# Graph layer with residual layernorm: the last tile's loads and transposes in four lots, a drain behind GpSimd's last load, and all late roots on GpSimd

## The chip, the cores and the metric

The kernel runs on one core of one Trainium2 chip. The metric is the device time of one execution in microseconds (us), lower is better. Five engines work side by side, each through its own program in order: TensorE (PE, with its weight loads shown apart as PEld), VectorE (DVE), ScalarE (ACT), GpSimd (POOL) and SyncE (SP). They meet in semaphores: an instruction can wait until a semaphore has reached a value. Sixteen DMA engines move data between the chip's memory (HBM) and the on-chip buffer.

## The reference

```
h   = x @ W                         # x is 8192 x 64, W is 64 x 64
out = adj @ h + b                   # adj is 8192 x 8192, fp32, dense in memory: 268 MB
y   = x + out
result = (y - mean(y)) / sqrt(var(y) + 1e-5)     # over the 64 features of each row
```

All is fp32. adj is read once and takes nearly all of the traffic.

## The kernel before

**Tiles.** adj is cut into 64 tiles (n = 0 to 63) of 128 rows. A tile is loaded in four parts (s = 0 to 3), each 128 partitions by 2048 columns, into one of five ring slots. Each partition holds a quarter of a row of adj, so that VectorE's transposes of 32 by 32 blocks, done in place (`turn`), give what TensorE multiplies by h. Sixteen blocks (b) of four tiles each (t = n mod 4) are normalised together; LAST is block 15, tiles 60 to 63.

**Loads.** GpSimd issues every load as an indirect DMA: 248 parts of 1 MB for tiles 0 to 61 (`load_part`, line 509), then pieces for tiles 62 and 63 (line 570). These two tiles are cut by columns into lots: before, each has two lots of 1024 columns, and each lot is loaded as four pieces (one for each s) of 128 x 1024 fp32. The indices of the pieces are made early, by iotas at line 556.

**VectorE.** For each tile it waits for each part to land and turns it. Between the tiles stand, in a fixed order written by hand, the statistics of blocks (`row_stats`, `row_shift`) and of the last four tiles (`tile_moments`, `tile_rstd`, `tile_apply`). After the last part of tile 61 comes `row_shift(13)`, which waits for GpSimd's root of block 13; only behind it come the turns of tile 62. Each lot of tiles 62 and 63 is turned in four instructions of 128 x 1024, one for each s.

**GpSimd behind its last load.** `block_rstd(13)`, `block_rstd(14)`, which add epsilon and raise to the power -0.5, then for tiles 60 and 61 (t = 0, 1) the same root and a scale and shift. The roots for tiles 62 and 63 (t = 2, 3) are made on VectorE by `tile_rstd`: ten small instructions, an integer guess and three Newton steps.

**TensorE.** For tile 62 and 63 it waits until a whole lot is turned (`lot_turned`), then multiplies the lot's chunks of 32 columns. At chunk 8 of a tile's first lot it folds the sums of the tile before (`tile_to_rows`), for which ScalarE must have copied them (`sum_left`).

**ScalarE at the end** works in this order: sums of tile 61, `normalise(13)`, `tile_apply(0)`, `normalise(14)`, sums of tile 62, `tile_apply(1)`, sums of tile 63. `normalise(b)` waits for VectorE's `row_shift(b)`.

**SyncE** stores each block when it is normalised, and at the very end the last tiles one by one. When the programs of all engines have ended, each engine runs a drain that the program's end puts there (line 61 in the profile).

Of the kernel before, what the change touches and what calls it, by code (L numbers as in the profile page):

```python
# [5 lines left out]
def gnn_residual_layernorm(nc: bass.Bass, x: bass.AP, adj: bass.AP, w: bass.AP, bias: bass.AP, out: bass.AP):  # L6
# [9 lines left out]

    fp32 = mybir.dt.float32
    uint32 = mybir.dt.uint32
    int32 = mybir.dt.int32
    ENG = mybir.EngineType  # L20
    ALU = mybir.AluOpType
    ACT = mybir.ActivationFunctionType

    P = 128
    SQ = 32
# [6 lines left out]
    SPT = P // SQ  # L32
    TPB = ROWS // P
    TILES = N // P
# [5 lines left out]
    EPS = 1e-5  # L40
    LAST = BLOCKS - 1

    LOTS = {TILES - 2: (1024, 1024), TILES - 1: (1024, 1024)}
    END = TILES - len(LOTS)
    PAIRS = (TILES - 2 * TPB) // 2
    PAIRED = 2 * PAIRS
# [4 lines left out]
    HALF = TPB // 2  # L51
    TURN = 1024
    POOLED = 2
    STEPS = 3
    MAGIC = 0x5F3759DF - (1 << 31)
    assert len(BANKS) == PAIRS and VPT * 2 * 8 == SQ
    assert XP == 2 * SQ and CHUNKS == XP and 2 * QUAD >= XP * F
    assert all(sum(widths) == QUAD for widths in LOTS.values())
# [2 lines left out]
    with ctx:  # L61
        def sb(name, shape, dtype=fp32):
            return ctx.enter_context(nc.sbuf_tensor(name, shape, dtype))
# [4 lines left out]
        def sem(name):  # L68
            return ctx.enter_context(nc.semaphore(name))
# [21 lines left out]
        eps = sb("eps", [P, TPB])  # L91
        minus_half = sb("minus_half", [P, TPB])
        var_eps = sb("var_eps", [P, 2, TPB])
        half_var = sb("half_var", [P, 1])
        halved = sb("halved", [P, 1], int32)
        root = [sb(f"root{i}", [P, 1]) for i in range(STEPS + 1)]
        slope = sb("slope", [P, 1])
        late_stats = sb("late_stats", [P, TPB, 6])
        late_moments = sb("late_moments", [P, TPB, 2])
        late_var = sb("late_var", [P, TPB])  # L100
# [38 lines left out]
        normed_ready = sem("normed_ready")  # L139
        late_stats_ready = sem("late_stats_ready")  # L140
        late_moments_ready = sem("late_moments_ready")
        late_var_ready = sem("late_var_ready")
        late_rstd_ready = sem("late_rstd_ready")
        late_scaled_ready = sem("late_scaled_ready")
        late_shift_ready = sem("late_shift_ready")
        late_applied = sem("late_applied")
        root_ready = sem("root_ready")
        late_normed_ready = sem("late_normed_ready")
        last_stored = sem("last_stored")
        stored = [sem(f"stored{i}") for i in range(2)]  # L150
# [5 lines left out]
        def lots(n):  # L156

            at = 0
            for k, width in enumerate(LOTS[n]):
                yield k, at, width, ring[:, :, n % RING, at:at + width]  # L160
                at += width


        lot_turns = {}
        for n, widths in LOTS.items():
            for k, width in enumerate(widths):
                lot_turns[n, k] = max(lot_turns.values(), default=0) + SPT * width // TURN

        def wraps(i):

# [237 lines left out]
        @block.vector  # L408
        def _(dve):
            def row_stats(b):  # L410
                if b > 0:

                    dve.wait_ge(shift_ready, b)
                dve.wait_ge(rows_left, 2 * b + 2)
                for t in range(TPB):
                    last = nc.vector.bn_stats(stats[:, t, :], rows_sb[:, b % 2, t, :])  # L416
                last.then_inc(stats_ready, 1)
                dve.wait_ge(stats_ready, b + 1)
                for t in range(TPB):
                    last = nc.vector.bn_aggr(moments[:, t, :], stats[:, t, :])  # L420
                last.then_inc(moments_ready, 1)

            def row_shift(b):

                i = b % 2
                dve.wait_ge(rstd_ready, b + 1)
                if b >= 2:
                    dve.wait_ge(normed_ready, b - 1)
                nc.vector.scalar_tensor_tensor(shift[:, i, :], moments[:, :, 0], -1.0, rstd[:, i, :],  # L429
                                               ALU.mult, ALU.mult).then_inc(shift_ready, 1)  # L430

            def tile_moments(t):
                dve.wait_ge(late_rows_ready, t + 1)
                nc.vector.bn_stats(late_stats[:, t, :], late_ps[t][:, 0:F]).then_inc(late_stats_ready, 1)  # L434
                dve.wait_ge(late_stats_ready, t + 1)
                nc.vector.bn_aggr(late_moments[:, t, :], late_stats[:, t, :]).then_inc(late_moments_ready, 1)  # L436

            def tile_rstd(t):


                done = (t - POOLED) * (STEPS * 2 + 2)
                dve.wait_ge(late_moments_ready, t + 1)
                nc.vector.tensor_scalar(late_var[:, t:t + 1], late_moments[:, t, 1:2], EPS, None, ALU.add)
                nc.vector.tensor_scalar(half_var[:, :], late_moments[:, t, 1:2], EPS, 0.5,
                                        ALU.add, ALU.mult).then_inc(late_var_ready, 1)
                dve.wait_ge(late_var_ready, t - POOLED + 1)
                nc.vector.tensor_scalar(halved[:, :], late_var[:, t:t + 1].bitcast(int32), 1, None,
                                        ALU.logical_shift_right).then_inc(root_ready, 1)
                dve.wait_ge(root_ready, done + 1)
                nc.vector.tensor_scalar(root[0][:, :].bitcast(int32), halved[:, :], -1, MAGIC,  # L450
                                        ALU.mult, ALU.add).then_inc(root_ready, 1)
                for i in range(STEPS):
                    dve.wait_ge(root_ready, done + 2 + 2 * i)
                    nc.vector.tensor_scalar(slope[:, :], root[i][:, :], root[i][:, 0:1], half_var[:, 0:1],  # L454
                                            ALU.mult, ALU.mult).then_inc(root_ready, 1)
                    dve.wait_ge(root_ready, done + 3 + 2 * i)
                    to = late_rstd[:, t:t + 1] if i == STEPS - 1 else root[i + 1][:, :]
                    nc.vector.tensor_scalar(to, slope[:, :], 1.5, root[i][:, 0:1],  # L458
                                            ALU.subtract, ALU.mult).then_inc(root_ready, 1)

            def tile_apply(t):
                dve.wait_ge(root_ready, (t - POOLED + 1) * (STEPS * 2 + 2))
                nc.vector.tensor_scalar(late_normed[:, t, :], late_ps[t][:, 0:F], late_moments[:, t, 0:1],
                                        late_rstd[:, t:t + 1], ALU.subtract, ALU.mult).then_inc(late_normed_ready, 1)

            def turn(at):
                return nc.vector.transpose(at, at)  # L467

            for n in range(END):
                b, t = divmod(n, TPB)  # L470
                for s in range(SPT):
                    dve.wait_ge(part_landed[n % RING][s], (n // RING + 1) * 16)
                    turn(ring[:, s, n % RING, :].rearrange("p (c r) -> p c r", r=SQ)).then_inc(part_turned, 1)
                if t == 0 and b >= 2:
                    row_stats(b - 2)
                elif t == 2 and b >= 2 or n == END - 1:
                    row_shift(b - 2)
            for n in LOTS:
                for k, at, width, lot in lots(n):
                    subs = TURN // width  # L480
                    for s in range(0, SPT, subs):
                        for landed in lot_landed[n, k][s:s + subs]:
                            dve.wait_ge(landed, 16)
                        turn(lot[:, s:s + subs, :].rearrange("p s (c r) -> p s c r", r=SQ)).then_inc(lot_turned, 1)
                    if (n, k) == (END, 0):
                        row_stats(LAST - 1)
                        tile_moments(0)
                    elif (n, k) == (END, 1):
                        row_shift(LAST - 1)
                    elif (n, k) == (END + 1, 0):  # L490
                        tile_moments(1)
            tile_moments(2)
            tile_rstd(2)
            tile_apply(2)
            tile_moments(3)
            tile_rstd(3)
            tile_apply(3)

        @block.gpsimd
        def _(pool):  # L500
# [65 lines left out]
            for n in LOTS:  # L566
                pool.wait_ge(tile_done, done_with(n - RING))
                for k, at, width, place in lots(n):
                    for s in range(SPT):
                        pool.indirect_dma_start(  # L570
                            place[:, s, :], None, adj.rearrange("n (a w) -> (n a) w", w=width),
                            bass.IndirectOffsetOnAxis(ap=piece[:, lot, s:s + 1], axis=0),
                        ).then_inc(lot_landed[n, k][s], 16)
                    lot += 1
            block_rstd(LAST - 2)
            block_rstd(LAST - 1)
            for t in range(POOLED):
                pool.wait_ge(late_moments_ready, t + 1)
                pool.tensor_tensor(late_var[:, t:t + 1], late_moments[:, t, 1:2], eps[:, t:t + 1],
                                   ALU.add).then_inc(var_eps_ready, 1)  # L580
                pool.wait_ge(var_eps_ready, LAST + t + 1)
                pool.tensor_tensor(late_rstd[:, t:t + 1], late_var[:, t:t + 1], minus_half[:, t:t + 1],
                                   ALU.pow).then_inc(late_rstd_ready, 1)
                pool.wait_ge(late_rstd_ready, t + 1)
                pool.tensor_tensor(late_scaled[:, t:t + 1], late_moments[:, t, 0:1], late_rstd[:, t:t + 1],
                                   ALU.mult).then_inc(late_scaled_ready, 1)
# [28 lines left out]
```

## Time and profile before

| | us |
|---|---|
| median of 3 runs | 667.33 (666.96 to 668.46) |
| time of the profiled execution | 666.95 |
| its span, first to last instruction | 665.2 |
| mean granted TensorE clock | 0.931 of full speed |

The sum in the prediction is made on the profiled execution's own clock: times such as 634.22 are us from the start of its span. 1.75 us lie around the span (666.95 - 665.2), and the median of the runs is 0.38 us above this execution. In rows of the timeline the first number is the start, the second the time from the group's start to its end, x is the count; brackets hold the idle time before it and who ended it.

### The profile page before, as it was taken

Reading aid. Unit: us, or ns where it says so; the run is one execution under the profiler, and the core shown is the slowest. Engines: PE = TensorE matmul, PEld = TensorE weight load, DVE = VectorE, ACT = ScalarE, POOL = GpSimd, SP = SyncE. Lnnn points to the kernel's source line nnn. Section 1 sums busy time; section 2 is a strip of 40 time slices with the busy share of each in tenths; the row PEclk is TensorE's granted clock in tenths of the full one; section 3 lists DMA queues with packets and bytes.
Section 4 is the critical chain, followed back from the end, with each engine's and each line's share of the span. In section 5 each row is a group of like instructions: output and inputs, shape, how many; then the busy total and the mean of one; then the engine's idle time right before and its main releaser. Section 6 shows DMA issues by size and latency. Waiting matters only on the chain.

```text
span 665.2 us, 11691 instructions
## 1 busy us (share of the span) xinstructions
PE 556.1 (84%) x5184; PEld 421.3 (63%) x5184; DVE 606.2 (91%) x429; ACT 75.9 (11%) x205; POOL 275.3 (41%) x336
## 2 busy tenths in 40 slices
PE   4698688898788798788898878898888899799896
PEld 4587566566555476555575556565655566589896
DVE  2899999998999999999999999999999999999997
ACT  3400000001010100101001010100101001011120
POOL 7604443325443334542335442434533435437610
PEclk9989888998889989889988979988889979899898
DMA  8999999999999999999999999999999999999991
GB/s 350 424 422 420 420 421 420 421 420 422 422 420 423 422 423 421 424 422 422 421 422 423 421 423 423 423 421 423 422 422 422 421 424 422 423 419 420 418 407 67
DMA packets 41164, 273.07 MB, mean 411 GB/s; under 512 B 5296, under 2 KB 7216, under 8 KB 9264
## 3 DMA queue, kind: packets, MB, share of 16 engines
q0 software_dynamic: 38016, 268.45, 97.0%
q1 hardware_dynamic: 2880, 4.20, 1.8%
q8 instruction: 19, 0.31, 0.2%
q10 hardware_dynamic: 240, 0.03, 0.0%
q14 instruction: 9, 0.07, 0.0%
HBM read 270.57 MB, written 2.10 MB: 410 GB/s over the span
## 4 chain that ended last, share of the span: by engine, by line
DMA 41%; PE 38%; POOL 9%; DVE 8%; issue 4%; ACT 0%; POOLq 0%; DVEq 0%; ACTq 0%
DMA ring<-in_adj_dram,quarter 41%; PE acc L326 33%; POOL ring L509 9%; DVE ring L467 7%; PE acc L331 3%; PE rows_ps L346 1%; PE acc L339 1%; POOL quarter L503 0%; DVE slope L454 0%; ACT sum_t L279 0%; DVE stats L416 0%; DVE late_moments L436 0%; DVE late_stats L434 0%; DVE root L458 0%; PE late_ps L352 0%
## 5 line engine op out<-in xcount | busy, mean ns | idle before, releaser
L467 DVE STREAM_TRANSPOSE ring<-ring 128x2048 f32<-128x2048 f32 (+1 forms) x264 | 587.9, 2238 | 52.7 <-DMA ring<-in_adj_dram,quarter 49.9
L326 PE MATMUL acc<-ring,h 128*64 128x256 f32 x3584 | 451.6, 403 | 89.6 <-DVE ring L467 89.6
L326 PEld LDWEIGHTS acc<-ring,h 128*64 128x64 f32 x3584 | 310.4, 145 | 203.6 <-DVE ring L467 96.9
L509 POOL DMA_INDIRECT ring<-in_adj_dram,quarter x248 | 234.5, 945 | 347.8 <-PE acc L326 280.6
L331 PE MATMUL acc<-ring,h 128*64 128x128 f32 x1024 | 62.4, 278 | 3.8 <-DVE ring L467 2.7
L331 PEld LDWEIGHTS acc<-ring,h 128*64 128x64 f32 x1024 | 59.1, 140 | 5.1 <-issue 2.9
L263 ACT ACTIVATE sum_t<-acc,bias_col 128x256 f32<-128x256 f32 x22 | 10.4, 474 | 243.6 <-PE acc L326 243.6
L233 ACT COPY rows_sb<-rows_ps 128x128 f32<-128x128 f32 x30 | 8.0, 266 | 215.9 <-PE rows_ps L346 215.9
L339 PEld LDWEIGHTS acc<-x_t,ident 128*64 128x64 f32 x256 | 26.7, 178 | 7.1 <-issue 6.9
L339 PE MATMUL acc<-x_t,ident 128*64 (+1 forms) x256 | 27.3, 265 | 0.0
L346 PEld LDWEIGHTS rows_ps<-fold,half_sum 128*128 128x128 f32 x120 | 15.6, 190 | 10.7 <-issue 10.7
L241 ACT ACTIVATE normed<-rows_sb,shift,rstd 128x64 f32<-128x64 f32 x60 | 21.5, 428 | 0.7 <-DVE shift L429 0.7
L346 PE MATMUL rows_ps<-fold,half_sum 128*128 128x64 f32 x120 | 19.7, 287 | 0.0
L223 ACT COPY half_sum<-sum_t 128x256 f32<-128x256 f32 x30 | 19.4, 647 | 1.2
L304 PE MATMUL acc<-ident,ring 128*64 128x128 f32 x128 | 9.6, 318 | 9.2 <-DMA ring<-in_x_dram 9.2
L570 POOL DMA_INDIRECT ring<-in_adj_dram,piece x16 | 15.1, 945 | 4.9 <-issue 4.9
L536 POOL TENSOR_TENSOR rstd<-var_eps,minus_half 128x4 f32<-128x4 f32 x15 | 15.5, 1036 | 1.2
L304 PEld LDWEIGHTS acc<-ident,ring 128*64 128x64 f32 x128 | 8.9, 165 | 9.7 <-issue 9.2
L259 ACT ACTIVATE sum_t<-acc,bias_col 128x128 f32<-128x128 f32 x12 | 3.8, 364 | 61.2 <-PE acc L326 61.2
L416 DVE BATCH_NORM_STATS2 stats<-rows_sb 128x6 f32<-128x64 f32 x60 | 8.5, 202 | 1.3 <-ACT rows_sb L233 1.3
L533 POOL TENSOR_TENSOR var_eps<-moments,eps 128x4 f32<-128x4 f32 x15 | 3.2, 212 | 13.4 <-DVE moments L420 13.0
L314 PE MATMUL h_ps<-w,x_t 128*128 128x128 f32 x64 | 7.5, 278 | 1.0 <-ACT x_t L208 1.0
(43 smaller groups left out, 47.7 us busy)
## 6 DMA issues: line engine op xcount, KB each, us to landing
ring<-in_adj_dram,quarter POOLq DMA_INDIRECT x248, 17.6
ring<-in_x_dram SPq DMA_DIRECT2D x1, 2048.0 KB, 8.3
out_dram<-normed SPq DMA_DIRECT2D x15, 128.0 KB, 7.0
ring<-in_adj_dram,piece POOLq DMA_INDIRECT x16, 26.2
out_dram<-late_normed SPq DMA_DIRECT2D x4, 32.0 KB, 2.0
w<-in_L_gnn_W_dram ACTq DMA_DIRECT2D x2, 16.0 KB, 6.4
bias_col<-in_L_gnn_b_dram ACTq DMA_DIRECT2D x1, 0.2 KB
```

Source lines behind the costliest of these rows:

```text
L223: nc.scalar.copy(half_sum[:, :, :], sum_t[:, b % 2, :].rearrange("m (p t) -> m t p", t=TPB)[:, t:t + HALF, :]).then_inc(half_ready, 1)
L241: last = nc.scalar.activation(normed[:, b % 2, t, :], rows_sb[:, b % 2, t, :], ACT.Identity, bias=shift[:, b % 2, t:t + 1], scale=rstd[:, ...
L263: nc.scalar.activation(sum_t[:, b % 2, t * P:(t + 2) * P], bank(2 * i)[:, 0:2 * P], ACT.Identity, bias=bias_col[:, 0:1]).then_inc(sum_left, 2)
L304: last = nc.tensor.matmul(xt_ps[g % 2][e * F:(e + 1) * F, n * P:(n + 1) * P], x_sb[:, e * SQ + g * GROUP + n, :], ident[:, :], start=True, ...
L326: return nc.tensor.matmul(bank(2 * i)[e * F:(e + 1) * F, 0:2 * P], h[:, chunk, :], rows, start=(chunk < 2), stop=(chunk >= CHUNKS - 2))
L331: return nc.tensor.matmul(bank(n)[e * F:(e + 1) * F, 0:P], h[:, chunk, :], rows, start=(chunk < 2), stop=(chunk >= CHUNKS - 2))
L339: nc.tensor.matmul(at, ident[:, e * F:(e + 1) * F], x_t[:, bass.ds(v, VPT), a, :], start=False, stop=False)
L346: last = nc.tensor.matmul(rows_ps[:, t * F:(t + 1) * F], half_sum[:, t, :], fold[:, :], start=True, stop=True)
L467: return nc.vector.transpose(at, at)
L509: pool.indirect_dma_start(ring[:, s, n % RING, :], None, adj_quarters, bass.IndirectOffsetOnAxis(ap=quarter[:, j:j + 1], axis=0),).then_in ...
L536: pool.tensor_tensor(rstd[:, b % 2, :], var_eps[:, b % 2, :], minus_half[:, :], ALU.pow).then_inc(rstd_ready, 1)
L570: pool.indirect_dma_start(place[:, s, :], None, adj.rearrange("n (a w) -> (n a) w", w=width), bass.IndirectOffsetOnAxis(ap=piece[:, lot, s ...
```

## The change

Tile 63 is loaded and turned in four lots of 512 columns in place of two of 1024. Its loads become 16 pieces of 128 x 512 in place of 8 of 128 x 1024. Lots of 512 are turned two pieces to an instruction (128 x 2 x 512), but the last lot piece by piece (four instructions of 128 x 512).

GpSimd gets a drain behind its last load, ahead of `block_rstd(13)`. It then makes the roots of all four late tiles; for t = 2 and 3 it makes only the root, and VectorE's `tile_apply` waits for it. `tile_rstd` goes away.

VectorE's order at the end moves: `row_stats(14)` and `tile_moments(0)` from behind lot (62, 0) to behind lot (62, 1); `row_shift(14)` from behind (62, 1) to behind (63, 0), where `tile_moments(1)` stays; `tile_moments(2)` from behind the last lot to behind (63, 2).

```diff
-    LOTS = {TILES - 2: (1024, 1024), TILES - 1: (1024, 1024)}
+    LOTS = {TILES - 2: (1024, 1024), TILES - 1: (512, 512, 512, 512)}
...
+        def subs(n, k):
+            return 1 if (n, k) == (TILES - 1, len(LOTS[n]) - 1) else TURN // LOTS[n][k]
...
-                lot_turns[n, k] = max(lot_turns.values(), default=0) + SPT * width // TURN
+                lot_turns[n, k] = max(lot_turns.values(), default=0) + SPT // subs(n, k)
...
-            def tile_rstd(t):
...
             def tile_apply(t):
-                dve.wait_ge(root_ready, (t - POOLED + 1) * (STEPS * 2 + 2))
+                dve.wait_ge(late_rstd_ready, t + 1)
...
-                    subs = TURN // width
-                    for s in range(0, SPT, subs):
-                        for landed in lot_landed[n, k][s:s + subs]:
+                    for s in range(0, SPT, subs(n, k)):
+                        for landed in lot_landed[n, k][s:s + subs(n, k)]:
                             dve.wait_ge(landed, 16)
-                        turn(lot[:, s:s + subs, :].rearrange("p s (c r) -> p s c r", r=SQ)).then_inc(lot_turned, 1)
-                    if (n, k) == (END, 0):
+                        turn(lot[:, s:s + subs(n, k), :].rearrange("p s (c r) -> p s c r", r=SQ)).then_inc(lot_turned, 1)
+                    if (n, k) == (END, 1):
                         row_stats(LAST - 1)
                         tile_moments(0)
-                    elif (n, k) == (END, 1):
+                    elif (n, k) == (END + 1, 0):
                         row_shift(LAST - 1)
-                    elif (n, k) == (END + 1, 0):
                         tile_moments(1)
-            tile_moments(2)
-            tile_rstd(2)
+                    elif (n, k) == (END + 1, 2):
+                        tile_moments(2)
             tile_apply(2)
             tile_moments(3)
-            tile_rstd(3)
             tile_apply(3)
...
+            pool.drain()
             block_rstd(LAST - 2)
             block_rstd(LAST - 1)
-            for t in range(POOLED):
+            for t in range(TPB):
                 pool.wait_ge(late_moments_ready, t + 1)
...
+                if t >= POOLED:
+                    continue
```

## Rows read from the trace of the kernel before

**Rows 1.** The page: the span, and the DMA engines' busy tenths in 40 slices.
```profile
span 665.2 us, 11691 instructions
...
DMA  8999999999999999999999999999999999999991
```
**Rows 2.** The chain that ended last, its end: start, us, engine, work.
```profile
655.43 3.74 PE acc L331 x64
659.19 0.38 ACT sum_t L279
659.61 0.45 PE late_ps L352 x2
662.86 0.35 DVE late_normed L463
```
**Rows 3.** Timeline, GpSimd: first and last of the 16 piece loads, then block 13's root.
```profile
607.13 0.95 POOL L570 DMA_INDIRECT ring<-in_adj_dram,piece  x1 [0.30 <-issue]
...
625.88 0.94 POOL L570 DMA_INDIRECT ring<-in_adj_dram,piece  x1 [0.30 <-issue]
...
626.84 0.21 POOL L533 TENSOR_TENSOR var_eps<-moments,eps 128x4 f32<-128x4 f32 x1
627.13 1.03 POOL L536 TENSOR_TENSOR rstd<-var_eps,minus_half 128x4 f32<-128x4 f32 x1
```
**Rows 4.** Timeline, VectorE, from tile 61's last part to tile 63's first lot.
```profile
634.18 0.12 DVE L429 SCALAR_TENSOR_TENSOR shift<-moments,rstd 128x4 f32<-128x4 f32 x1
...
634.22 4.61 DVE L467 STREAM_TRANSPOSE ring<-ring 128x1024 f32<-128x1024 f32 x4
...
640.09 0.61 DVE L416 BATCH_NORM_STATS2 stats<-rows_sb 128x6 f32<-128x64 f32 x4 [1.26 <-ACT rows_sb L233]
...
641.36 4.59 DVE L467 STREAM_TRANSPOSE ring<-ring 128x1024 f32<-128x1024 f32 x4
```
**Rows 5.** Drains, by source line 61 (program's end) and 603 (its start).
```profile
L61 POOLq DRAIN  x1: 6523/6523/6523, 652.1 to 652.1; - x1
...
L603 POOLq DRAIN  x1: 169/169/169, 0.3 to 0.3; - x1
```
**Rows 6.** Line 570, the last piece alone: its issue, and its issue to landing.
```profile
L570 POOL DMA_INDIRECT ring<-in_adj_dram,piece x1: 942/942/942, 625.9 to 625.9; - x1
...
DMA to landing us min/median/max: 28.1/28.1/28.1
```
**Rows 7.** Groups by shape: loads and transposes (busy us, mean ns).
```profile
L467 DVE STREAM_TRANSPOSE ring<-ring 128x2048 f32<-128x2048 f32 x248 | 569.6, 2305 | 52.7 <-DMA ring<-in_adj_dram,quarter 49.9
...
L509 POOL DMA_INDIRECT ring<-in_adj_dram,quarter x248 | 234.5, 945 | 347.8 <-PE acc L326 280.6 <-issue 66.8 <-POOL quarter L503 0.3
```
**Rows 8.** DMA queues: 560 to 580 (8 KB rows), 634 to 644 (4 KB), 645 to 650 (stores).
```profile
q0 software_dynamic: 1158, 8.44, 101.2%
...
q0 software_dynamic: 1117, 4.08, 102.1%
...
q1 hardware_dynamic: 227, 0.18, 10.9%
```
**Rows 9.** Timeline, GpSimd's root for tile 61, and VectorE's statistics of tile 63.
```profile
650.68 0.18 DVE L436 BATCH_NORM_AGGREGATE late_moments<-late_stats 128x2 f32<-128x6 f32 x1
...
651.21 0.55 POOL L582 TENSOR_TENSOR late_rstd<-late_var,minus_half 128x1 f32<-128x1 f32 x1
...
660.08 0.23 DVE L434 BATCH_NORM_STATS2 late_stats<-late_ps 128x6 f32<-128x64 f32 x1 [1.69 <-PE late_ps L352]
```
**Rows 10.** TensorE behind a gap: windows (PEclk third from last), then the timeline.
```profile
624.00:626.00 2.00, 2.00 (x25) 2.00 (x25) 1.97 (x7) 0.00 (x0) 1.39 (x3) 0.56 1.03 430
...
623.82 0.23 PEld L331 LDWEIGHTS acc<-ring,h 128*64 128x64 f32 x4 [2.87 <-issue]
...
624.38 5.26 PE L331 MATMUL acc<-ring,h 128*64 128x128 f32 x61
```
**Rows 11.** Timeline: ScalarE's `normalise(14)`, four instructions behind VectorE's shift.
```profile
646.03 1.44 ACT L241 ACTIVATE normed<-rows_sb,shift,rstd 128x64 f32<-128x64 f32 x4 [0.74 <-DVE shift L429]
```

More of the change, by code:

```diff
@@ L18, in gnn_residual_layernorm @@
     uint32 = mybir.dt.uint32
-    int32 = mybir.dt.int32
     ENG = mybir.EngineType
@@ L53, in gnn_residual_layernorm @@
     POOLED = 2
-    STEPS = 3
-    MAGIC = 0x5F3759DF - (1 << 31)
     assert len(BANKS) == PAIRS and VPT * 2 * 8 == SQ
@@ L93, in gnn_residual_layernorm @@
         var_eps = sb("var_eps", [P, 2, TPB])
[L94 to L97, printed above, removed]
         late_stats = sb("late_stats", [P, TPB, 6])
@@ L141, in gnn_residual_layernorm @@
         late_moments_ready = sem("late_moments_ready")
-        late_var_ready = sem("late_var_ready")
         late_rstd_ready = sem("late_rstd_ready")
@@ L146, in gnn_residual_layernorm @@
         late_applied = sem("late_applied")
-        root_ready = sem("root_ready")
         late_normed_ready = sem("late_normed_ready")
@@ L436, in tile_moments @@
                 nc.vector.bn_aggr(late_moments[:, t, :], late_stats[:, t, :]).then_inc(late_moments_ready, 1)
-            def tile_rstd(t):
[L441 to L459, printed above, removed]
             def tile_apply(t):
-                dve.wait_ge(root_ready, (t - POOLED + 1) * (STEPS * 2 + 2))
+                dve.wait_ge(late_rstd_ready, t + 1)
                 nc.vector.tensor_scalar(late_normed[:, t, :], late_ps[t][:, 0:F], late_moments[:, t, 0:1],
```

## The prediction

> **What bounds the kernel now.** I read the page first: the DMA engines are busy in nine tenths or more of all slices but the first and the last [rows 1], so until some 12 us before the end the kernel runs at the rate of its loads, and nothing in the change touches that stretch. What can move is the end. So the second view is the end of the chain of waits [rows 2]: VectorE's last turns end at 655.4, then one after the other come 64 matmuls of tile 63's second lot (3.74), ScalarE's sums (0.38), the fold (0.45), and VectorE's statistics, root and final scaling until 663.21 (662.86 + 0.35). The third view is the timeline of the last 60 us, GpSimd's loads first [rows 3], then VectorE [rows 4]. The reader is to see there that VectorE turns tile 62 from 634.22 on, directly behind `row_shift(13)`, and that GpSimd had the root which this shift needs ready at 628.16 (627.13 + 1.03), 6.0 us before VectorE asked for it. That slack is what the change spends. The fourth is the drains by source line [rows 5], the fifth the landing of the last piece [rows 6].
>
> **The change part by part.**
>
> *Eight more loads.* One load keeps GpSimd 1.25 us from start to start (607.13 to 625.88 in 15 steps [rows 3]). Its busy time is 945 ns for parts with 8 KB rows [rows 7] and 942 for pieces with 4 KB rows [rows 6], so I take no saving for 2 KB rows: 128 rows cost the same. Sixteen pieces for tile 63 in place of eight move the end of the last load from 626.82 to 626.82 + 8 x 1.25 = 636.8. Without any drain, block 13's root would be ready at 636.8 + 1.35 (626.82 to 628.17 [rows 3]) = 638.2, and VectorE, free at 634.2, would stand 4.0 us at `row_shift(13)`. Behind that wait are queued all turns of tiles 62 and 63, and TensorE waits for those. The indices of the eight pieces, made early, cost nothing: GpSimd is idle 280.6 us waiting for TensorE in its loads [rows 7], and the iotas fall into that time.
>
> *The loads themselves.* With completions counted in, an 8 KB row costs 1.012 x 20 x 16 / 1030 = 0.314 us of one DMA engine (8.44 MB in 20 us are 1030 rows, on 16 engines), a 4 KB row 1.021 x 10 x 16 / 996 = 0.164 [rows 8]. So a row costs 0.014 plus 0.150 for 4 KB, and a 2 KB row 0.089. Tile 63 is then 2048 x 0.089 / 16 = 11.4 us in place of 1024 x 0.164 / 16 = 10.5: 0.9 later. Against it, the stores of blocks 13 and 14, which shared the engines with the last loads (10.9% of 645 to 650 [rows 8], some 0.5 us, and about as much later), go behind them, since VectorE's stall holds back both blocks. The last landing was 625.88 + 28.1 = 654.0 [rows 6]. With + 0.9 and - 0.5 to - 1.7 it lies between 653.2 and 654.4; I take 653.7.
>
> *The drain.* The only drain of GpSimd behind loads is the one at the program's end: it lasts 6.523 us, from 652.1 to 658.65, where GpSimd's drain at the start took 0.169 [rows 5]. It began while the last piece was still on its way (654.0 [rows 6]) and ended 4.65 us behind that landing. No row shows what it does in that time, so I bound it. Lowest: a drain costs 0.17 as at the start. Between: 6.52 from wherever it begins, whatever has landed: 636.8 + 6.5 = 643.3. Highest: it waits for all loads issued before it and then takes 4.65 more: 653.7 + 4.65 = 658.35. I take that it goes through the loads in their order and waits for each that has not landed: the work for the older ones then hides while the last fly, and it ends 0.1 behind the last landing, at 653.8. The nearest row is GpSimd's end drain itself, which behind 264 loads is long and in which the last landing lies. This is the step that decides, and it is the one that no row proves.
>
> The Trainium skill says otherwise (VectorE: DVE Perf Modes, The DRAIN you can't avoid): the drains of a program's start and end take about 12 ns on all five engines. By that the drain would cost nothing; the trace disagrees for GpSimd, with 6,523 ns [rows 5]. The rival "cheap drain" below is what this rule would make.
>
> *The tail behind the drain.* Everything in it is known work. Root of block 13: 653.8 + 1.35 = 655.15; shift 0.12 and handover: turns from 655.36. Lot (62, 0) 4.61 to 659.97, lot (62, 1) 4.6 to 664.57 [rows 4]. `row_stats(14)` and `tile_moments(0)`: 1.27 (640.09 to 641.36 [rows 4]; the 1.26 of waiting ahead of it goes, as its rows are long there): 665.85. Tile 63's lots cost two turns each of the same 1024 elements, 2.3; with `row_shift(14)` and `tile_moments(1)` behind the first (0.5) and `tile_moments(2)` behind the third (0.4), the last lot starts at 673.7. Its four turns of 128 x 512 cost by the shapes 2305 [rows 7] and 4.61 / 4 about 0.59 each: turned at 676.0.
>
> TensorE: the 64 records of a 1024 lot take 3.74 at full clock [rows 2], a 512 lot 1.87. It will have been idle from tile 61's end, about 643, to 660.0. Behind a gap of 2.87 the granted clock was 0.56, near the lower of its two levels, and 61 records took 5.26 in place of 3.57 [rows 10]: 1.7 more for the first lot. With the additions of x and the fold (0.45 each [rows 2]) lot (62, 0) ends at 666.3, (62, 1) at 670.0, then tile 63 in four lots of 1.87 and again 0.9: 678.4. So TensorE is 0.5 late at the last lot (676.0 + 1.87 would be 677.9). ScalarE needs `tile_apply(0)` and `normalise(14)` (1.44 [rows 11], and a quarter of it) before tile 62's sums; these start at the later of its shift (668.3) and GpSimd's root chain, so the sums come at 670.5, 1 us before TensorE asks.
>
> Behind the last matmul: 0.91 to VectorE's statistics (659.17 to 660.08 [rows 2, 9]): 679.3; these 0.45 (0.23, 0.18 and a handover): 679.7; GpSimd's root 0.90 (from the statistics' end 650.86 to 651.21 + 0.55 [rows 9]) where VectorE's took 2.33 (660.53 to 662.86): 680.65 with the handover; scaling 0.35: 681.0. The root of tile 62 hides under TensorE's last lot as VectorE's did; GpSimd's end drain then finds nothing to wait for. So the end moves from 663.21 to 681.0, the span from 665.2 to 683.0, this execution's time to 684.75, and the median to **685** (+ 0.38).
>
> The gains that the edit does bring are in that sum: 1.87 of matmuls behind the last turn, 1.4 on the root. Without stall and drain they would be worth about 3 us.
>
> **The rivals.**
>
> *The drain is long again at the end.* If the first drain settles nothing, the end drain takes 6.5 from GpSimd's last root (680.6): span 687.4, median 689.5. For it: the drain is the only such row. Against it: the work would be done by then.
>
> *Fixed drain.* It ends at 643.3 (above), 10.5 before the forecast's: median 674.5. For it: the 6.52 doesn't show a wait. Against: it spans the last landing.
>
> *Cheap drain* (0.17; the change then does what it does without it). VectorE starts turning at 638.5, 4.2 late. It recovers the 1.26 wait, and TensorE's path runs over ScalarE (sums of tile 62 behind `normalise(14)`) to a last matmul at 660.8 + 0.2; the tail behind it is 2.6 to 2.7 in place of 4.0: end 663.6, median 667.7. If the end drain keeps its 6.5 behind a root that is now late (about 663), the span is 669.8 and the median 671.9. For it: the start's 0.169. Against it: 6.523.
>
> *Faster.* The drain is cheap and a load with 2 KB rows is issued faster. For no stall the root must be ready at 634.2, the last load out at 632.9: 16 loads from 617.1 in 15.8, so below 0.98 from start to start in place of 1.25. VectorE then ends with the last landing (654.4 plus one turn and the rest), TensorE 1.87 later, and the tail saves 1.4: median about 664. Against it: 942 and 945 ns at two row sizes.
>
> **How the numbers follow.** Forecast 0.80, long end drain 0.03, fixed drain 0.05, cheap drain 0.07 (0.05 of it with a hidden end drain, so within 0.2%, and 0.02 with 671.9), faster 0.05. The forecast's own range goes from 683.5 (landing at 652.3) to 690 (the 4.65 behind the landing); with 2.5 us for errors in the tail it holds nearly all of its 0.80, and with the long end drain the range 681 to 691 leaves out 2 in 10. About 0.2% (1.3 us) is what a measurement of this kernel can tell from no change. So faster by more has 0.05, within it 0.05, slower 0.80 + 0.03 + 0.05 + 0.02 = 0.90.
>
> **What would show it.** In the trace after: a drain on GpSimd from about 636.8 to about 654; VectorE waiting at `row_shift(13)` for GpSimd's root from 634.2 for some 21 us, the longest wait of the end; TensorE idle from 643 to 660 and then at the lower clock; the last turns near 676; GpSimd's end drain well under 1 us; the root behind tile 63's statistics near 0.9. The prediction is wrong if the drain ends before the last pieces land, or if tile 62's turns start before 640.

## The result: 2.9% slower, and the profile after

The changed kernel takes 686.39 us (median of 5 runs, 685.89 to 687.17) where the kernel before, run beside it, takes 666.96 (666.8 to 668.46): a ratio of 1.0291, 95% interval 1.028 to 1.0302. The forecast was 685 with 681 to 691. The profiled execution took 686.39, its span 684.6.

The page, against [rows 1]: the last two slices, some 34 us, have no DMA work to speak of, and VectorE stands still in the slice ahead of them.

```profile
span 684.6 us, 11700 instructions
...
DVE  3899999998999999999999999999999999999056
...
DMA  9999999999999999999999999999999999999900
```

The timeline, against [rows 3] and [rows 4]: GpSimd's last load, block 13's root, and VectorE's shift and turns of tile 62. The load starts at 636.20, ten us later than before; then GpSimd does nothing the profile names for 18.78 us, and VectorE has waited 23.44 us when its shift comes at 657.27 (before: 634.18).

```profile
636.20 0.95 POOL L540 DMA_INDIRECT ring<-in_adj_dram,piece  x1 [0.30 <-issue]
...
655.92 0.20 POOL L503 TENSOR_TENSOR var_eps<-moments,eps 128x4 f32<-128x4 f32 x1 [18.78 <-issue]
656.20 1.03 POOL L506 TENSOR_TENSOR rstd<-var_eps,minus_half 128x4 f32<-128x4 f32 x1
657.27 0.16 DVE L425 SCALAR_TENSOR_TENSOR shift<-moments,rstd 128x4 f32<-128x4 f32 x1 [23.44 <-POOL rstd L506]
657.35 9.12 DVE L440 STREAM_TRANSPOSE ring<-ring 128x1024 f32<-128x1024 f32 x8
```

GpSimd's drains by source line, against [rows 5]: the new one (line 546) and the one at the program's end (line 59). The record of the new one starts at 622.1, while its loads were still being issued; what can be read from it is its end, 622.1 + 33.745 = 655.85. The end drain, 6.523 before, is 0.646.

```profile
L546 POOLq DRAIN  x1: 33745/33745/33745, 622.1 to 622.1; - x1
```
```profile
L59 POOLq DRAIN  x1: 646/646/646, 681.7 to 681.7; - x1
```

The last piece, against [rows 6]: it landed at 636.2 + 16.2 = 652.4. The drain ended 3.4 us behind that.

```profile
L540 POOL DMA_INDIRECT ring<-in_adj_dram,piece x1: 949/949/949, 636.2 to 636.2; - x1
...
DMA to landing us min/median/max: 16.2/16.2/16.2
```

The end of the timeline, against [rows 9]: statistics of tile 63, GpSimd's root, VectorE's scaling. From 681.39 (681.21 + 0.18) to the scaling's start are 0.93 us, where VectorE's own root took 2.3.

```profile
681.21 0.18 DVE L432 BATCH_NORM_AGGREGATE late_moments<-late_stats 128x2 f32<-128x6 f32 x1
681.47 0.19 POOL L551 TENSOR_TENSOR late_var<-late_moments,eps 128x1 f32<-128x1 f32 x1 [5.35 <-DVE late_moments L432]
681.74 0.54 POOL L554 TENSOR_TENSOR late_rstd<-late_var,minus_half 128x1 f32<-128x1 f32 x1
682.32 0.34 DVE L436 TENSOR_SCALAR late_normed<-late_ps,late_moments,late_rstd 128x64 f32<-128x64 f32 x1 [0.93 <-POOL late_rstd L554]
```

### The profile page after: what moved, and what is told of

Read it like the earlier page. It is cut to its first block, busy times and chain, and to the rows that moved or that the text cites. A ratio compares the mean times of both kernels' runs of the same rounds, so it can differ in the third digit from the quotient of the medians.

```text
span 684.6 us, 11700 instructions
## 1 busy us (share of the span) xinstructions
PE 557.8 (81%) x5184; PEld 422.9 (62%) x5184; DVE 602.3 (88%) x411; ACT 75.9 (11%) x205; POOL 285.5 (42%) x356
## 4 chain that ended last, share of the span: by engine, by line
PE 38%; DMA 35%; POOL 13%; issue 8%; DVE 6%; POOLq 0%; ACT 0%
DMA ring<-in_adj_dram,quarter 35%; PE acc L322 33%; POOL ring L479 9%; DVE ring L440 5%; POOL ring L540 3%; PE acc L327 2%; PE acc L335 1%; PE rows_ps L342 1%; POOL rstd L506 0%; POOL quarter L473 0%; POOLq L546 0%; PE late_ps L348 0%; PE h_ps L348 0%; POOLq L59 0%; POOL var_eps L503 0%
## 5 line engine op out<-in xcount | busy, mean ns | idle before, releaser
L440 DVE STREAM_TRANSPOSE ring<-ring 128x2048 f32<-128x2048 f32 (+2 forms) x266 | 588.1, 2223 | 52.2 <-DMA ring<-in_adj_dram,quarter 49.3
L327 PEld LDWEIGHTS acc<-ring,h 128*64 128x64 f32 x1024 | 58.8, 139 | 25.3 <-issue 24.8
L540 POOL DMA_INDIRECT ring<-in_adj_dram,piece x24 | 22.8, 950 | 7.3 <-issue 7.3
L425 DVE SCALAR_TENSOR_TENSOR shift<-moments,rstd 128x4 f32<-128x4 f32 x15 | 1.8, 123 | 23.4 <-POOL rstd L506 23.4
L219 ACT COPY half_sum<-sum_t 128x256 f32<-128x256 f32 x30 | 19.4, 647 | 1.2
```

The costliest lines, as they stand in the source:

```text
L219: nc.scalar.copy(half_sum[:, :, :], sum_t[:, b % 2, :].rearrange("m (p t) -> m t p", t=TPB)[:, t:t + HALF, :]).then_inc(half_ready, 1)
L327: return nc.tensor.matmul(bank(n)[e * F:(e + 1) * F, 0:P], h[:, chunk, :], rows, start=(chunk < 2), stop=(chunk >= CHUNKS - 2))
L540: pool.indirect_dma_start(place[:, s, :], None, adj.rearrange("n (a w) -> (n a) w", w=width), bass.IndirectOffsetOnAxis(ap=piece[:, lot, s ...
```

## Experiments

Ratios are to the kernel before, run beside each kernel on the same chip.

**e1: the changed kernel without the drain.** Does the drain cost the time, or the lots and the order?

```diff
-            pool.drain()
             block_rstd(LAST - 2)
```

> The kernel after the change without its drain; nothing else. Theory 1 (the drain is what costs, by holding block 13's root until the last load has landed): VectorE stands only some 4 us at row_shift(13), for the eight more loads, tile 62's turns start near 638.4, and the last instruction of VectorE ends near 664; then the drain at GpSimd's program end starts near 663 and decides: the median is 667.7 if that drain is short where everything has long landed, 671.9 if it takes 6.5 us again. Its length there also tells what a drain costs when nothing is in flight. Theory 2 (the lots of 512 and the new order cost the time): still above 680.

Measured: 672.63 us, 1.0078 (1.0061 to 1.0095). Taking out one instruction gives 13.8 us back. VectorE's wait for the root falls from 23.44 to 5.49 us, which the eight more loads leave, and its last instruction ends at 664.60. Then the drain at the program's end shows itself (timeline, and the drain's row):

```profile
639.58 0.16 DVE L425 SCALAR_TENSOR_TENSOR shift<-moments,rstd 128x4 f32<-128x4 f32 x1 [5.49 <-POOL rstd L506]
...
663.68 0.54 POOL L553 TENSOR_TENSOR late_rstd<-late_var,minus_half 128x1 f32<-128x1 f32 x1
664.26 0.34 DVE L436 TENSOR_SCALAR late_normed<-late_ps,late_moments,late_rstd 128x64 f32<-128x64 f32 x1 [0.93 <-POOL late_rstd L553]
```
```profile
L59 POOLq DRAIN  x1: 7530/7530/7530, 663.6 to 663.6; - x1
```

It ends at 671.1, 6.9 us behind GpSimd's last root (664.22), and the span is 671.4. The last load had landed ten us earlier, at 654.1 (637.3 + 16.8).

```profile
DMA to landing us min/median/max: 16.8/16.8/16.8
```

So a drain behind 272 loads goes on for 6.9 us here with none of them in flight, and with the root of tile 63 on GpSimd this lies in the open: theory 1 with the long end drain. The four executions of this kernel lie 2.4 us apart (670.79 to 673.2), and the profiled one is the slowest, so 6.9 may be more than the usual.

**e2: the kernel before with the drain alone.** The last load is out ten us earlier than in the changed kernel; does the drain end earlier too?

```diff
+            pool.drain()
             block_rstd(LAST - 2)
```

> The kernel before the change with the drain alone, behind its last load (626.8). Theory 1 (the drain waits for every load issued before it, and takes some 3 to 5 us more): it ends 3 to 5 us behind the last landing, which is near 652 without stores beside it, so near 655 to 657, though it begins 10 us earlier than in the changed kernel; VectorE goes on near 657, the median is 686 to 690, as late as the changed kernel or later. Theory 2 (a drain is a fixed 6.5 us from where it begins, or proportional to the loads so far): it ends near 634, hidden by VectorE's own work, and the median stays near 667 to 668.

Measured: 688.16 us, 1.032 (1.0303 to 1.0337), slower than the changed kernel. The last load, the landing of the last piece, the drain and VectorE's shift:

```profile
626.20 0.94 POOL L570 DMA_INDIRECT ring<-in_adj_dram,piece  x1 [0.30 <-issue]
...
656.80 0.16 DVE L429 SCALAR_TENSOR_TENSOR shift<-moments,rstd 128x4 f32<-128x4 f32 x1 [22.57 <-POOL rstd L536]
```
```profile
L575 POOLq DRAIN  x1: 41622/41622/41622, 613.7 to 613.7; - x1
```
```profile
DMA to landing us min/median/max: 26.0/26.0/26.0
```

Issued at 626.2, landed at 652.2, drained at 613.7 + 41.6 = 655.3, 3.1 us later. The drain's end follows the landing and not its own place in the program; a fixed 6.5 us would have ended at 634. This also says that the drain alone makes the whole loss and more: the rest of the change gives some 1.8 us back.

**e3: an early drain, behind the first 20 loads.** What is the rest behind the landing made of?

```diff
                 if n == RING - 1:
+                    pool.drain()
                     pool.wait_ge(consts_ready, 1)
```

> The kernel before the change with one more drain behind tile 4's loads, the first 20 of them, some 29 us after the start. It asks how long a drain goes on behind the last landing when there are only 20 loads behind it. If the rest is a fixed cost of asking the queues: 3 to 5 us behind the landing, as in the changed kernel (3.45). If it is work per load (6.5 us for 264 loads, 25 ns each): under 0.6 us behind the landing. The drain at the program's end then tells the same once more: as long as before (6.5) if fixed, a little shorter if per load. The time grows by the few us for which the next loads are held back.

A single run: 675.63 us, 8.8 above the median of the kernel before, where I had expected a few. The last of the 20 loads and its landing, and the drain:

```profile
28.31 0.94 POOL L509 DMA_INDIRECT ring<-in_adj_dram,quarter  x1 [0.30 <-issue]
```
```profile
DMA to landing us min/median/max: 31.2/31.2/31.2
```
```profile
L549 POOLq DRAIN  x1: 40979/40979/40979, 19.4 to 19.4; - x1
```

It landed at 59.5 and the drain ended at 60.4: 0.9 us behind. The rest is not fixed; it is small behind few loads. The bound of 0.6 for work per load was a little low. The drain at the program's end, with 244 loads since the early one:

```profile
L61 POOLq DRAIN  x1: 4879/4879/4879, 660.7 to 660.7; - x1
```

It is 1.64 us shorter than before the change (6.523 [rows 5]), three times the 0.5 us that 20 loads at 25 ns would make. It ends at 665.6, 4.7 us behind GpSimd's last instruction (660.90) and 3.5 behind the last landing (635.8 + 26.3 = 662.1). Neither theory gives this number.

**e4: block 13's root ahead of the last eight loads, the drain behind the root of tile 61.** Everything the change does, with nothing urgent behind the drain.

```diff
                     lot += 1
+                    if (n, k) == (TILES - 1, 1):
+                        block_rstd(LAST - 2)
-            pool.drain()
-            block_rstd(LAST - 2)
             block_rstd(LAST - 1)
             for t in range(TPB):
+                if t == POOLED:
+                    pool.drain()
```

> The changed kernel with block 13's root moved ahead, between the loads of tile 63's second and third lot, and the drain moved behind the root of tile 61; all else as changed. Theory 1: no stall is left, VectorE turns tile 62 from 634, the last lot is turned with its landing near 654, TensorE ends near 656.5, and the drain, from about 652, ends 3 to 6 us later, just ahead of tile 63's root, so that the end drain is short: median 663 to 665, faster than before by 0.3 to 0.6%. Theory 2 (lots of 512 and the new order cost time): slower than before also here.

Measured: 664.89 us, 0.9971 (0.9959 to 0.9982): faster than both. VectorE has its shift at 633.76 without waiting. The drain ends at 657.76, 3.5 us behind the last landing (638.9 + 15.4), ahead of TensorE's last sums, and the end drain is 0.647. TensorE ends its sums at 658.3, where I had expected 656.5; e7 says why.

```profile
633.76 0.12 DVE L425 SCALAR_TENSOR_TENSOR shift<-moments,rstd 128x4 f32<-128x4 f32 x1
...
659.26 0.23 DVE L430 BATCH_NORM_STATS2 late_stats<-late_ps 128x6 f32<-128x64 f32 x1 [0.20 <-PE late_ps L348]
...
660.64 0.34 DVE L436 TENSOR_SCALAR late_normed<-late_ps,late_moments,late_rstd 128x64 f32<-128x64 f32 x1 [0.93 <-POOL late_rstd L556]
```
```profile
L551 POOLq DRAIN  x1: 9661/9661/9661, 648.1 to 648.1; - x1
```

**e5: the changed kernel without its drain, but with one in the middle (ahead of tile 32's loads).** Does a drain's own work go by the loads since the drain before it?

```diff
+                if n == TILES // 2:
+                    pool.drain()
                 for s in range(2 if n == 0 else 0, SPT):
...
-            pool.drain()
             block_rstd(LAST - 2)
```

> The changed kernel without its drain, but with a drain ahead of tile 32's loads, in the middle. The end drain then has 144 loads behind it since the last drain, in place of 272, and nothing in flight, as in the run without a drain (6.9 us from GpSimd's last root to its end). If a drain's work goes by the loads since the one before: about half, 3.4 to 4 us. If it is fixed: 6.9 again. The middle drain, with 20 loads or so in flight and 128 in all behind it, ends behind the last landing: 1 to 2.5 us by the first theory, 3 to 5 by the second. Its stall makes the kernel some 15 us longer, which says nothing by itself.

A single run: 679.43 us. The end drain, now with 144 loads since the middle one and nothing in flight, ends at 672.7 + 4.74 = 677.4, 4.2 us behind GpSimd's last root (672.70 + 0.54), where e1 with 272 had 6.9. That is not fixed, and a little above the 3.4 to 4 of the first theory. By these two executions 128 loads would be 2.7 us, 21 ns each, with some 1.2 us that don't go by loads. That price is not shown: the executions of e1 alone lie 2.4 us apart, and by it the end drain of e3, with 244 loads, would take 6.3 us from where it could begin, not 4.7. The middle drain (128 loads) ended at 332.2, 1.5 behind the last landing (314.4 + 16.3).

```profile
L59 POOLq DRAIN  x1: 4742/4742/4742, 672.7 to 672.7; - x1
```
```profile
L517 POOLq DRAIN  x1: 21686/21686/21686, 310.5 to 310.5; - x1
```

**e6: the roots alone.** The kernel before, with all four roots on GpSimd and a drain behind the root of tile 61.

```diff
...
-            tile_rstd(2)
...
-            tile_rstd(3)
...
-            for t in range(POOLED):
+            for t in range(TPB):
+                if t == POOLED:
+                    pool.drain()
...
```

> The kernel before the change with the roots of tiles 62 and 63 on GpSimd and a drain behind the root of tile 61: no lots of 512, no new order, block 13's root where it was. If a root on GpSimd is worth its 1.4 us on the path at the end: VectorE's end near 661.9, median 665.3 to 665.9 (ratio 0.998). If the drain, from 652 to 659, or GpSimd's answer eats it: 666.5 to 667.3 (no difference).

Measured: 665.84 us, 0.9984 (0.9975 to 0.9993). The move of the root is worth about 1 us when its drain is out of the way.

**e7: the lots alone.** The kernel before, with lots of 512 and the new order, block 13's root ahead as in e4, the roots on VectorE, and no drain.

```diff
-    LOTS = {TILES - 2: (1024, 1024), TILES - 1: (1024, 1024)}
+    LOTS = {TILES - 2: (1024, 1024), TILES - 1: (512, 512, 512, 512)}
...
-            block_rstd(LAST - 2)
+                    if (n, k) == (TILES - 1, 1):
+                        block_rstd(LAST - 2)
...
```

> The kernel before the change with the lots of 512 and the new order of VectorE alone, the roots on VectorE as before, no drain, and block 13's root moved ahead between tile 63's second and third lot so that nothing waits for the eight more loads. If the gain of the kernel with both (-2.0 us) comes from the root alone, TensorE being behind from tile 61 on: the median is 666.2 to 667.2 (same). If the lots give back the 1.87 us of matmuls behind the last turn: 664.5 to 665.5.

Measured: 666.36 us, 0.9997 (0.9988 to 1.0006): no difference that can be told. VectorE has tile 63 turned at 655.4, as before, and the lots should let TensorE end 1.87 us earlier. But TensorE is not waiting there. Its rows run on from tile 62 into tile 63 without a gap:

```profile
644.36 6.44 PE L335 MATMUL acc<-ring,h 128*64 128x128 f32 x113
...
652.09 6.33 PE L335 MATMUL acc<-ring,h 128*64 128x128 f32 x110
...
659.35 0.23 DVE L438 BATCH_NORM_STATS2 late_stats<-late_ps 128x6 f32<-128x64 f32 x1 [1.36 <-PE late_ps L356]
```

VectorE's statistics of tile 63 start at 659.35 where they started at 660.08 [rows 9]: 0.7 in place of 1.87.

**e8: the changed kernel with block 13's root ahead, the drain where it was.** Is the price that of what is queued behind the drain?

```diff
                     lot += 1
+                    if (n, k) == (TILES - 1, 1):
+                        block_rstd(LAST - 2)
             pool.drain()
-            block_rstd(LAST - 2)
             block_rstd(LAST - 1)
```

> The changed kernel with block 13's root moved ahead between the loads of tile 63's second and third lot; the drain stays where the change put it, ahead of block 14's root. If the price of the drain is what is queued behind it and needed next: VectorE turns tile 62 and tile 63's first lot from 634 to 646.5, then stands at row_shift(14) until the drain's end (655.9) and block 14's root (1.3), 657.3; three lots, TensorE's 1.9 and the tail then end near 669.5: median 672 to 675, half of the loss. If a drain slows the engines or the loads by itself: above 680.

Measured: 678.35 us, 1.0168 (1.0153 to 1.0184), between the two theories. VectorE did what the first one says: it stood at `row_shift(14)`, until 659.17, which is 1.9 us later than expected, as the last landing came at 654.3 and the drain ended at 657.7. The tail was longer than expected, for TensorE:

```profile
659.17 0.16 DVE L425 SCALAR_TENSOR_TENSOR shift<-moments,rstd 128x4 f32<-128x4 f32 x1 [11.67 <-POOL rstd L506]
...
662.54 0.69 PE L348 MATMUL late_ps<-fold,sum_t 128*128 128x64 f32 x2 [10.32 <-ACT sum_t L275]
...
663.16 8.91 PE L327 MATMUL acc<-ring,h 128*64 128x128 f32 x110
```
```profile
664.00:666.00 2.00, 2.00 (x24) 2.00 (x22) 1.97 (x6) 0.00 (x0) 0.73 (x2) 0.50 0.07 16
```

ScalarE's sums of tile 62 stand behind `normalise(14)`, so TensorE sat 10.32 us in the middle of tile 63, and then ran at a granted clock of 0.50 (third column from the end), the lower of its levels: 110 records took 8.91 us where e4 and e7 have 6.33. My expectation had left out both. The loss is 11.6 us in place of 19.4: moving one root out from behind the same drain gives back 8.

## Why the prediction came out as it did, point by point

**The eight more loads.** Right: 1.25 us each, the last one out at 637.15 (forecast 636.8). In e1, where no drain stands behind it, VectorE waits 5.49 us at `row_shift(13)`, as the last load is out at 638.2 there; I had 4.0 to 4.2.

**The landing.** 652.4, forecast 653.7. The row's price held: from 644 to 646 the loads moved 0.77 MB at a share of 102.5%, so 0.0872 us for a 2 KB row (forecast 0.089). The term of the stores was too small: I had taken off 1.2 us, and in e2, with the loads of the kernel before and these stores held back, the last landing came 1.8 earlier than before (652.2 against 654.0). In the changed kernel it came 0.2 behind that of e2, where I had put the finer rows of tile 63 at 0.9 and the measured price makes 0.7; what took up the rest is not shown.

**The drain.** The step that decides was right in kind: the drain waits for the loads issued before it. e2 shows it, as a drain that begins ten us earlier ends at the same time. The size was wrong: the drain doesn't end 0.1 us behind the last landing, but 3.45. Where it could begin 5.8 us or more ahead of that landing, it ended 3.1 to 3.5 behind it with 264 to 272 loads (the changed kernel, e2, e4, e8, the end drain of e7), 1.5 with 128 and 0.9 with 20. I had assumed that the work for older loads hides entirely while the last fly. Only a part does: with nothing in flight it took 6.9 us for 272 loads and 4.2 for 144, against 3.45 and, for 128, 1.5 behind the landing. Why that part stays, and by what the work goes, is not shown: it is more behind more loads, but one price for each load does not fit (e5). The 4.65 of [rows 5, 6], my upper bound, may come of a later start: there the drain could begin only 1.7 us ahead of the landing. In e6, 2.0 ahead, it ended 4.3 behind; but e3's end drain, 1.2 ahead with 244 loads, ended only 3.5 behind.

The errors of landing (- 1.3) and drain (+ 3.3) make the drain's end 2.05 late. That they partly cancel is luck: the median is 1.4 us off (686.39 against 685), and with the drain's error alone it would have been some 2.7.

The rule of the Trainium skill (VectorE: DVE Perf Modes, The DRAIN you can't avoid), some 12 ns for a drain of a program's start and end, agrees here with four engines at the start (7 to 10 ns in the changed kernel) and with SyncE's end drain (7 ns). It does not hold for GpSimd, with 169 ns at the start and a record of 7,530 ns at the end behind 272 loads (e1). The end records of TensorE, VectorE and ScalarE in the changed kernel (384 to 483 ns) overlap their last instruction, which takes 0.34 to 0.43 us.

**The end drain** afterwards is short: 0.646, of which the last root is most; as forecast. An engine's end drain begins when its own program is through, and not when all are: in the kernel before, GpSimd's ran from 652.1 to 658.65 [rows 5], beside VectorE's work, which went on to 663.21. That is why its 6.5 us didn't show there.

**The tail.** From VectorE's first turn of tile 62 to the end I had 25.6 us (655.36 to 681.0); it took 25.3 (657.35 to 682.66). The low clock behind TensorE's gap is there: in 660 to 666 the granted clock is 0.50, and it is back at full by 668.

```profile
660.00:662.00 2.00, 0.00 (x0) 0.00 (x0) 2.00 (x3) 0.00 (x0) 0.00 (x0) 0.50 0.07 25
...
664.00:666.00 2.00, 2.00 (x15) 1.55 (x13) 2.00 (x3) 0.00 (x0) 0.00 (x0) 0.50 0.00 0
...
668.00:670.00 2.00, 2.00 (x42) 2.00 (x38) 2.00 (x4) 0.00 (x0) 1.76 (x5) 1.00 0.00 0
```

**"Without stall and drain about 3 us."** Wrong. With both out of the way (e4) the change is worth 0.29%, 2.0 us. The root alone gives 1.0 (e6), and the 1.87 us for the smaller last lot failed: alone it gives nothing that can be told (e7). I had read from the chain [rows 2] that TensorE waits for the last turns, and it does, by 0.35 us in the kernel before and 0.34 in e6 (the first and the second line); but it comes from tile 62 with hardly any slack, so it can use little of turns that come earlier (0.7 us in e7).

```profile
655.42 3.47 PEld L331 LDWEIGHTS acc<-ring,h 128*64 128x64 f32 x64 [0.35 <-DVE ring L467]
```
```profile
655.29 3.71 PE L331 MATMUL acc<-ring,h 128*64 128x128 f32 x64 [0.34 <-DVE ring L467]
```

**The rivals.** The fixed drain is out (e2), the cheap drain too. So is the end drain that is long again (0.646), and with 1.25 us for each load the faster issue (its bound, 16 loads in 15.8 us, is 0.99 us for each, and not 0.98). What the change would have been without the drain, with the end drain in the open, was priced at 671.9 and measured at 672.63 (e1).

## What to carry to other kernels

A drain on GpSimd behind its loads was in every run here a wait for all of them, and every small result behind it in that program waits too: before placing one, list what is queued behind it and who needs it first. GpSimd's drain at the program's end went on for 4.2 us (144 loads) to 6.9 us (272) behind its last instruction with no load in flight, so work moved to the end of GpSimd's program brings it onto the path. If a drain is wanted, put it where nothing behind it is urgent before some 3.5 us behind the last landing, as in e4. And a shorter last piece only helps if the engine behind it has caught up: look whether that engine's previous work ends well before the piece is ready.

## What the runs showed of the hardware that I had not expected

Rows of 2 KB did not become packets of 2 KB. In 644 to 646 the loads' 236 packets, of which 48 are under 512 bytes, carry 0.77 MB: about 4.1 KB for each of the other 188, the size of the packets of the 4 KB rows.

```profile
DMA packets 236, 0.77 MB, mean 385 GB/s; under 512 B 48, under 2 KB 48, under 8 KB 236
...
q0 software_dynamic: 236, 0.77, 102.5%
```

That agrees with what the Trainium skill says of a packet on this path (DMA: Bandwidth & Descriptors, SWDGE vs HWDGE vs iDMA): preferably up to 4,096 bytes, of several descriptors. It is no ceiling here: the 8 KB rows went in packets of 8 KB. From 560 to 580 in the kernel before, 1030 packets of 1195 are not under that size, and they carry the 8.44 MB of the loads [rows 8].

```profile
DMA packets 1195, 8.46 MB, mean 423 GB/s; under 512 B 144, under 2 KB 165, under 8 KB 165
```

A row of half the size thus costs 0.0872 / 0.164 = 0.53 of one of 4 KB, and cutting the last tile finer was nearly free in DMA time; its price was GpSimd's 1.25 us for each load.
